# Gate statistics read two heads at once in a post-norm attention and expert layer

## Chip, cores and metric
One core of one Trainium2 chip. The metric is device time of one execution in microseconds (us), the median over runs.

## What is computed
The layer takes 16 sequences of 512 tokens with 256 channels (4 heads of 64). It is a delta-rule attention, a residual with layer norm, and a mixture of 8 experts with a second residual and norm. The change lies in the gate of the attention. Four paths (a short and a long causal filter of v, the delta rule's output, and v itself) are weighed per token and head, and the gate sees the mean and variance of each path over each head's 64 channels:

```python
paths = (short, longp, delta, v)
def stats(p):
    m = p.mean(-1)
    va = p.var(-1)
    return jnp.stack([m, va], -1).reshape(B, L, H * 2)
gate_in = jnp.concatenate([hidden_states] + [stats(p) for p in paths], -1)
hmid = jax.nn.gelu(gate_in @ gate_w1.T + gate_b1, approximate=False)
```

## The kernel before
The program has three parts. The first makes v and its two filtered forms and writes them to memory. The second, `delta_and_gate`, works through eight pairs of sequences; pair i has 8 tiles of 128 tokens (`PT`), four of each sequence (`TPB`). The third sorts tokens to experts and computes these. Pair 0 and the last two pairs are written out, pairs 1 to 5 are a loop.

Every engine has its own instruction list, and semaphores order them. Within a step, work of three pairs is interleaved: the recurrence of pair i (`recur`), the projections, norms and triangular solve of pair i + 1 (`stage1b`, `solver`, `merge`), and the output projection, layer norm and routing of pair i - 1 (`add_out`, `row_stats`, `choose`, `place`). Where PE would sit idle, `spin` gives it filler matmuls (L763) whose results nobody reads.

On DVE (VectorE) a step runs so:

- `recur`: the statistics of v (`bn(q, 2)` for four tiles), then four recurrence steps, among them convolution taps (L1459), state updates (L1592, L1594), outputs (L1599), residuals (L1578), and the statistics of the other paths as their rows come: `bn(s, k)` with s the tile and k the path (0 short, 1 long, 2 v, 3 delta). One `bn` handles tile s of both sequences: eight `bn_stats` (L1566), one for each head, each of 64 columns. Between the output of step 1 and the state update of step 2 stands `bn(0, 0)`.
- `stage1b`: norms (L1465, which waits for PE's turn L759), scaled keys, `late_rows` (five `bn`), taps, `choose`, the second norm, then `stats` (L1669 to L1683), the nine closing instructions that make mean and variance from the halves, and split them in a rounded high part and a low part for the matmul; then `place`.
- `solver`: 60 dependent instructions over z, and a transposed copy of its result (L1533).
- `merge_and_mix`: the softmax of the gate (L1691 to L1714; L1701 waits for ACT's exponentials, L1357), the weighing of the paths (L1723, L1724, L1725, each 1024 columns), one set of taps, and the merges of the solved blocks (L1538).

A `bn_stats` leaves six numbers: count, mean and sum of squared deviations of the columns with even index, and the same three of those with odd index. They stand in `bnst`; `f[..., 1]`, `f[..., 2]` are mean and squared sum of the even half, `f[..., 4]`, `f[..., 5]` of the odd half.

Around this, on the other engines: PE turns the closed statistics (L1005) and runs the gate (L1015, L1018), then the products of pair i + 1 (L806), fillers, the projection (L745) and the merges (L882, L898 and on). SP writes the solver's result z and its transposed copy to memory (L603, L605) and loads back two blocks (L609). ACT's queue loads three blocks of z (L1340) and two of the transposed copy (L1344), behind its own copies of PE's products. When ACT's L1344 has landed, POOL (GpSimd) masks the 128x4096 matrix `at_t` in place (L698), and afterwards waits for the next pair.

Of the kernel before, what the change touches and what calls it, by code (L numbers as in the profile page):

```python
# [24 lines left out]
F32R = mybir.dt.float32r  # L25
# [3 lines left out]
ALU = mybir.AluOpType  # L29
# [3 lines left out]
P = 128  # L33
BATCH, SEQ, D = 16, 512, 256
HEADS, DH = 4, 64
# [3 lines left out]
CH = D // P  # L39
PAIRS = BATCH // 2  # L40
PT = 2 * TPB
# [8 lines left out]
def need(eng, sem, value):  # L50

    if isinstance(value, int) and value <= 0:
        return
    eng.wait_ge(sem, value)
# [349 lines left out]
STATS = 32  # L404
LANE = 32
PATHS = 4
# [19 lines left out]
def delta_and_gate(nc, t, keep):  # L426

    with ExitStack() as ctx:
        def sb(name, shape, dt=F32):
            return ctx.enter_context(nc.sbuf_tensor("B_" + name, shape, dt))  # L430
# [4 lines left out]
        def sem(name):  # L435
            return ctx.enter_context(nc.semaphore("B_" + name))
# [33 lines left out]
        xg_own = sb("xg", [P, CH, SEQ])  # L470
        sh = sb("sh", [P, 2, TPB, D]); lo = sb("lo", [P, 2, TPB, D]); x1, slot_u = keep["x1"], keep["slot_u"]
        hid = sb("hid", [P, HID_CH, SEQ])
        bnst = sb("bn", [P, PT, PATHS, HEADS, 6]); dm = sb("dm", [P, PT, STATS // 2]); gst = sb("gst", [P, PT, 3, STATS])
        st_t = sb("st_t", [3 * STATS, SEQ], F32R)
        lg = sb("lg", [P, UNITS, PATHS]); s32 = sb("s32", [P, UNITS]); r32 = sb("r32", [P, UNITS])
        o_t = sb("o_t", [P, 2, CH, SEQ])
# [34 lines left out]
        st_dve, st_turned, st_kept = sem("stats_dve"), sem("stats_turned"), sem("stats_kept")  # L511
# [15 lines left out]
        POOL_C = 14 + 4 + 6  # L527
        SOLVE = 2 * (BLK - 2)
        FILLS = 6
        LN, RT, ST = 8, 13, 10  # L530
        tails = (TR, B3)
        top2, m_acc = keep["top2"], keep["m_acc"]

# [3 lines left out]
        with nc.Block() as block:  # L537
# [892 lines left out]
            def _(dve):  # L1430
                V = nc.vector
# [16 lines left out]
                low = slice(2 * STATS, 3 * STATS)  # L1448
# [30 lines left out]
                def stage1b(p, last=None, first=False):  # L1479
# [32 lines left out]
                    if not first:  # L1512
                        stats(p - 1)
# [46 lines left out]
                def bn(s, k):  # L1560

                    for b in range(2):
                        n_ = b * TPB + s
                        src = (sh[:, b, s], lo[:, b, s], v_tok[:, n_], delta[:, n_])[k]
                        for h in range(HEADS):
                            w = V.bn_stats(bnst[:, n_, (0, 1, 3, 2)[k], h, :], src[:, h * DH:(h + 1) * DH])  # L1566
                    return w

                def recur(i, has_prev, has_next):
# [34 lines left out]
                    for q in range(TPB):  # L1604
                        bn(q, 2)
# [4 lines left out]
                    if has_prev:  # L1610
                        add_out(i - 1, 0)
                        row_stats(i - 1, 0)
                        dve.wait_ge(r_out, 4 * i + 1)
                    else:
                        dve.wait_ge(r_out, 4 * i + 1)
                        bn(0, 3)

                    residual(1)
                    if has_prev:
                        bn(0, 3)  # L1620
# [41 lines left out]

                def stats(i):
                    f = bnst[:].rearrange("p t k h s -> p t (k h) s")
                    g = gst[:, :, 1].rearrange("p t (a s) -> p t a s", s=2)
                    c = ST * i
                    dve.wait_ge(st_dve, c + 1)
                    need(dve, st_turned, 2 * i)
                    V.tensor_tensor(g[:, :, :, 0], f[:, :, :, 1], f[:, :, :, 4], ALU.add).then_inc(st_dve, 1)  # L1669
                    V.tensor_tensor(dm[:], f[:, :, :, 1], f[:, :, :, 4], ALU.subtract).then_inc(st_dve, 1)  # L1670
                    V.tensor_tensor(g[:, :, :, 1], f[:, :, :, 2], f[:, :, :, 5], ALU.add).then_inc(st_dve, 1)
                    dve.wait_ge(st_dve, c + 4)
                    V.scalar_tensor_tensor(dm[:], dm[:], 0.25, dm[:], ALU.mult, ALU.mult).then_inc(st_dve, 1)
                    V.tensor_scalar(g[:, :, :, 0], g[:, :, :, 0], 0.5, None, ALU.mult).then_inc(st_dve, 1)
                    dve.wait_ge(st_dve, c + 6)
                    V.scalar_tensor_tensor(g[:, :, :, 1], g[:, :, :, 1], 1.0 / DH, dm[:], ALU.mult,
                                           ALU.add).then_inc(st_dve, 1)

                    dve.wait_ge(st_dve, c + 7)
                    V.tensor_copy(gst[:, :, 0].bitcast(F32R), gst[:, :, 1]).then_inc(st_dve, 1)  # L1680
                    dve.wait_ge(st_dve, c + 8)
                    V.tensor_tensor(gst[:, :, 1], gst[:, :, 1], gst[:, :, 0], ALU.subtract).then_inc(st_dve, 1)
                    V.tensor_copy(gst[:, :, 2], gst[:, :, 0]).then_inc(st_dve, 1)  # L1683

                def softmax(i):
# [186 lines left out]
                def step(i, has_prev, has_next, has_after):  # L1872
                    recur(i, has_prev, has_next)
                    if has_next:
                        stage1b(i + 1, i - 1 if has_prev else None)
                        solver(i + 1)
                    else:
                        choose(i - 1)
                        stats(i)
                        place(i - 1)  # L1880
                    merge_and_mix(i, has_next, has_after)
# [469 lines left out]
def post_norm_layer(nc, t):  # L2351

    t = dict(t)
    for name, shape in (
        ("v_d", (TOKENS, D)), ("short_d", (TOKENS, D)), ("long_d", (HEADS, P // 2, 2 * TILES * DH)), ("x1_d", (TOKENS, D)),
        ("scr_a", (NBLK, BLK, UNITS, BLK)), ("scr_x", (P, BLK, BLK)), ("scr_xt", (P, BLK, BLK)),

        ("xs_d", (SPARE + EXTRA * P, ROW)), ("y_d", (TOPK * TOKENS + (NEXP + EXTRA) * P, D)),
    ):
        t[name] = nc.dram_tensor(name, shape, F32, kind="Internal").ap()  # L2360
    conv_and_fir(nc, t)
    with ExitStack() as ctx:
        def sb(name, shape, dt=F32):
            return ctx.enter_context(nc.sbuf_tensor(name, shape, dt))

        area = sb("area", [P, 3 * UNITS * P])
        wgu = area[:, 0:NEXP * CH * GU].rearrange("p (e c n) -> p e c n", e=NEXP, c=CH)
        wd = area[:, NEXP * CH * GU:NEXP * CH * (GU + D)].rearrange("p (e c n) -> p e c n", e=NEXP, c=CH)
        keep = {
            "area": area, "wgu": wgu, "wg": wgu[:, :, :, 0:D], "wu": wgu[:, :, :, D:GU], "wd": wd,  # L2370
            "experts_in": ctx.enter_context(nc.semaphore("experts_in")),

            "x1": sb("x1", [P, 2, TPB, ROW]), "slot_u": sb("slot_u", [P, PT * TOPK], U32),

            "top2": sb("top2", [P, TILES * TOPK]), "m_acc": sb("m_acc", [P, NEXP], BF16),
        }
        delta_and_gate(nc, t, keep)
        experts_and_combine(nc, t, keep)
# [41 lines left out]
```

## Time and profile before

| what | us |
|---|---|
| median of the runs | 1926.37 |
| another run | 1919.24 |
| the profiled execution | 1926.54 |
| its span, first to last instruction | 1924.80 |
| PE busy | 1521.7 |
| DVE busy | 1351.6 |
| ACT busy | 951.2 |
| POOL busy | 437.7 |

Between the span and the execution's own time lie 1.74 us outside the program's instructions. Times in the rows below count from the span's start. A row of a timeline gives the start, the length of the run of like instructions, engine, line and operation, what is written and read, how many instructions ("x4"), and in brackets how long the engine sat idle before it and what ended that.

### The profile page before, as it was taken

How to read it: one execution, taken by the hardware profiler on the slowest of the kernel's cores; microseconds unless marked ns; L12 is line 12 of the kernel's file. 1: busy time of each engine (PE TensorE's matmuls, PEld its weight loads, DVE VectorE, ACT ScalarE, POOL GpSimd, SP SyncE). 2: the span in 40 equal slices, each digit the busy share in tenths (PEclk: the TensorE clock that was granted, in tenths of full speed). 3: DMA queues.
4: the chain of work that ended last, by engine and by line, in shares of the span. 5: the costliest groups of instructions: out<-in, count | busy, mean ns of one | idle time of the engine just before them, and what ended most of it. 6: DMA issues, size and time to landing. Idle time of an engine off the chain costs nothing. (4 is left out here: it accounts for less than half of the span.)

```text
span 1924.8 us, 40883 instructions
## 1 busy us (share of the span) xinstructions
PE 1521.7 (79%) x12507; PEld 1127.7 (59%) x12508; DVE 1351.6 (70%) x3875; ACT 951.2 (49%) x1990; POOL 437.7 (23%) x473
## 2 busy tenths in 40 slices
PE   6776075879999999999999999997535999999800
PEld 3446044746747747657657567476234888888700
DVE  7996055778788887887887887886446455554488
ACT  6771160355455554654654555551442555555434
POOL 6783200000030030040030120300314333333300
PEclk9997595988999999999999999988757999999955
DMA  6548832022243153233333342333614633333295
GB/s 203 187 163 241 188 67 53 12 70 70 79 117 94 55 131 100 56 109 99 81 85 99 97 112 77 76 90 87 198 66 138 199 105 102 102 105 100 80 372 195
DMA packets 297373, 224.36 MB, mean 117 GB/s; under 512 B 173472, under 2 KB 265632, under 8 KB 296960
## 3 DMA queue, kind: packets, MB, share of 16 engines
q1 hardware_dynamic: 225600, 158.84, 29.2%
q0 software_dynamic: 15232, 43.53, 6.3%
q10 hardware_dynamic: 56384, 19.93, 4.4%
q8 instruction: 95, 1.56, 0.4%
q14 instruction: 62, 0.51, 0.1%
HBM read 130.42 MB, written 91.82 MB: 115 GB/s over the span
## 5 line engine op out<-in xcount | busy, mean ns | idle before, releaser
L2035 POOL DMA_INDIRECT y_d<-C_yb,C_dest x136 | 131.7, 968 | 234.9 <-ACT C_yb L2146 232.5
L1459 DVE SCALAR_TENSOR_TENSOR B_conv<-B_ps_x,B_cw,B_conv 128x511 f32<-128x511 f32 (+2 forms) x192 | 143.3, 747 | 42.6 <-ACT B_conv L1177 37.6
L688 POOL MEMSET B_z<- 128x256 f32 (+4 forms) x40 | 6.3, 215 | 716.7 <-DMA B_z<-scr_a 716.7
L422 POOL DMA_INDIRECT xs_d<-x,slot_u x128 | 133.3, 1042 | 134.0 <-DVE m_acc L1861 97.2
L2265 DVE TENSOR_TENSOR C_av<-C_sg,C_ps_g 128x256 f32<-128x256 f32 x136 | 57.3, 421 | 94.9 <-ACT C_sg L2140 94.9
L1177 ACT ACTIVATE B_conv<-B_ps_x,B_cw 128x512 f32<-128x512 f32 x64 | 43.8, 685 | 161.3 <-PE B_ps_x L745 159.8
L745 PE MATMUL B_ps_x<-B_xa,B_wk 128*128 128x512 f32 x128 | 68.2, 660 | 67.4 <-DVE B_sel L1451 44.8
L2069 PE MATMUL C_ps_g<-C_w_high,C_xt_high 128*128 x272 | 120.0, 441 | 0.3 <-issue 0.3
L2277 DVE TENSOR_TENSOR C_avt_low<-C_ps_a,C_avt_high 128x256 fp32r<-128x256 f32 x136 | 57.8, 425 | 84.4 <-ACT C_avt_high L2135 84.4
L2069 PE MATMUL C_ps_g<-C_w_high,C_xt_low 128*128 x272 | 108.2, 398 | 0.0
L2069 PE MATMUL C_ps_g<-C_w_low,C_xt_high 128*128 x272 | 107.4, 395 | 0.0
L2140 ACT ACTIVATE C_sg<-C_ps_g 128x256 f32<-128x256 f32 x136 | 52.4, 385 | 108.4 <-PE C_ps_g L2069 108.3
L763 PE MATMUL B_ps_x<-B_wo,B_ident 128*128 128x512 f32 x182 | 91.4, 642 | 0.0
L1526 DVE TENSOR_TENSOR B_zt<-B_z 128x30 f32<-128x30 f32 (+14 forms) x240 | 80.1, 334 | 12.0 <-DMA B_z<-scr_a 2.7
L1529 DVE TENSOR_TENSOR B_z<-B_z,B_zt 128x30 f32<-128x30 f32 (+14 forms) x240 | 79.8, 333 | 8.2
L2069 PE MATMUL C_ps_y<-C_w_high,C_avt_high 128*128 x272 | 79.9, 294 | 4.2 <-DVE C_avt_low L2277 4.1
L355 DVE SCALAR_TENSOR_TENSOR A_work<-A_ps_x,A_cw,A_work 128x511 f32<-128x511 f32 (+2 forms) x96 | 71.6, 746 | 16.5 <-ACT A_work L308 14.1
L2146 ACT ACTIVATE C_yb<-C_ps_y 128x256 f32<-128x256 f32 x136 | 52.3, 385 | 62.0 <-PE C_ps_y L2069 58.0
L1320 ACT ACTIVATE B_hid<-B_ps_x,B_b 128x512 f32<-128x512 f32 x64 | 43.9, 688 | 71.4 <-PE B_ps_x L1018 71.3
L2057 PE MATMUL C_ps_x<-C_ident,C_xb 128*128 128x128 f32 x272 | 52.7, 276 | 31.4 <-DMA C_xb<-xs_d 31.4
L745 PEld LDWEIGHTS B_ps_x<-B_xa,B_wk 128*128 128x128 f32 x128 | 23.7, 204 | 90.9 <-issue 67.8
L937 PEld LDWEIGHTS B_ps_b<-B_ru,area 128*128 128x128 f32 x512 | 66.5, 207 | 17.4 <-issue 11.7
(333 smaller groups left out, 4366.0 us busy)
## 6 DMA issues: line engine op xcount, KB each, us to landing
C_xb<-xs_d SPq DMA_DIRECT2D x136, 132.0 KB, 2.1
C_w_high<-y_d SPq DMA_DIRECT2D x12, 1024.0 KB, 14.0
A_band<-fir_long POOLq DMA_DIRECT2D x32, 256.0 KB, 5.4
A_work<-xT SPq DMA_DIRECT2D x16, 512.0 KB, 5.0
v_d<-A_v_tok SPq DMA_DIRECT2D x16, 512.0 KB, 3.5
short_d<-A_sh_tok SPq DMA_DIRECT2D x16, 512.0 KB, 3.2
B_xa<-xT SPq DMA_DIRECT2D x8, 1024.0 KB, 5.8
B_v_tok<-v_d SPq DMA_DIRECT2D x8, 1024.0 KB, 5.7
```

Source lines behind the costliest of these rows:

```text
L355: nc.vector.scalar_tensor_tensor(conv[:, n % 2, k:], ps_x[n % 2][:, :SEQ - k], cw[:, n % CH, 3 - k:4 - k], conv[:, n % 2, k:], ALU.mult, A ...
L422: pool.indirect_dma_start(t["xs_d"][:, :], bass.IndirectOffsetOnAxis(ap=slot_u[:, c:c + 1], axis=0), x1[:, b, j, :], None).then_inc(done, 16)
L745: i = mm(X[g % 2][:], w[:, c, m * P:(m + 1) * P], xa[:, c, b * SEQ:(b + 1) * SEQ], start=c == 0, stop=c == CH - 1)
L763: mm(bank[:], ident[:], wo[:].rearrange("p c n -> p (c n)"), start=True, stop=True)
L937: w = mm(B2[:, c * DH:(c + 1) * DH], mt[:, (b * TPB + s) * HEADS + h, :], r_sb[:, b, h, :], start=True, stop=True)
L1459: V.scalar_tensor_tensor(conv[:, g % 2, k:], X[g % 2][:, :SEQ - k], cw[:, g // 4, gg % CH, 3 - k:4 - k], conv[:, g % 2, k:], ALU.mult, ALU ...
L1526: V.tensor_tensor(zt[:, 0:left, 0:j], z[:, j + 1:, j:j + 1].to_broadcast([P, left, j]), z[:, j:j + 1, 0:j].to_broadcast([P, left, j]), ALU ...
L1529: V.tensor_tensor(z[:, j + 1:, 0:j], z[:, j + 1:, 0:j], zt[:, 0:left, 0:j], ALU.add).then_inc(solve, 1)
L2035: pool.indirect_dma_start(t["y_d"][:, :], bass.IndirectOffsetOnAxis(ap=dest[:, q:q + 1], axis=0), yb[:, u], None).then_inc(y_out[u], 16)
L2069: w = mm(out, left[lp][:, u, c, :], right[rp][:, bass.ds(e, 1), c, :], start=n_ == 0, stop=n_ == CH * len(PRODUCTS) - 1)
L2265: V.tensor_tensor(av[:, u], sg[:, u], ps_g[u][:, D:GU], ALU.mult).then_inc(act_ok, 1)
L2277: V.tensor_tensor(flat(avt[1]), ps_a[u][:, 0:D], flat(avt[0]), ALU.subtract).then_inc(a_low, 1)
```

## The change
One `bn_stats` now reads two heads (128 columns) through a pattern that takes a column of the first head, then the same column of the second, and so on. The columns with even index are then the first head and those with odd index the second, and the six numbers are those of two heads. `bnst` keeps three numbers for each head. The closing needs no joining of halves: it rounds mean and variance into the high part, and takes the low part as the difference.

```diff
-        bnst = sb("bn", [P, PT, PATHS, HEADS, 6]); dm = sb("dm", [P, PT, STATS // 2]); gst = sb("gst", [P, PT, 3, STATS])
+        bnst = sb("bn", [P, PT, PATHS, HEADS, 3]); gst = sb("gst", [P, PT, 3, STATS])
...
-        LN, RT, ST = 8, 13, 10
+        LN, RT, ST = 8, 13, 6
...
-                        for h in range(HEADS):
-                            w = V.bn_stats(bnst[:, n_, (0, 1, 3, 2)[k], h, :], src[:, h * DH:(h + 1) * DH])
+                        for m in range(CH):
+                            out = bnst[:, n_, (0, 1, 3, 2)[k], 2 * m:2 * m + 2, :].rearrange("p h s -> p (h s)")
+                            w = V.bn_stats(out, src[:, m * P:(m + 1) * P].rearrange("p (h d) -> p d h", h=2))
...
                     f = bnst[:].rearrange("p t k h s -> p t (k h) s")
-                    g = gst[:, :, 1].rearrange("p t (a s) -> p t a s", s=2)
+                    part = lambda k: gst[:, :, k].rearrange("p t (a s) -> p t a s", s=2)
+                    high, low = part(0), part(1)
                     c = ST * i
                     dve.wait_ge(st_dve, c + 1)
                     need(dve, st_turned, 2 * i)
-                    V.tensor_tensor(g[:, :, :, 0], f[:, :, :, 1], f[:, :, :, 4], ALU.add).then_inc(st_dve, 1)
-                    V.tensor_tensor(dm[:], f[:, :, :, 1], f[:, :, :, 4], ALU.subtract).then_inc(st_dve, 1)
-                    V.tensor_tensor(g[:, :, :, 1], f[:, :, :, 2], f[:, :, :, 5], ALU.add).then_inc(st_dve, 1)
-                    dve.wait_ge(st_dve, c + 4)
-                    V.scalar_tensor_tensor(dm[:], dm[:], 0.25, dm[:], ALU.mult, ALU.mult).then_inc(st_dve, 1)
-                    V.tensor_scalar(g[:, :, :, 0], g[:, :, :, 0], 0.5, None, ALU.mult).then_inc(st_dve, 1)
-                    dve.wait_ge(st_dve, c + 6)
-                    V.scalar_tensor_tensor(g[:, :, :, 1], g[:, :, :, 1], 1.0 / DH, dm[:], ALU.mult,
-                                           ALU.add).then_inc(st_dve, 1)
-
-                    dve.wait_ge(st_dve, c + 7)
-                    V.tensor_copy(gst[:, :, 0].bitcast(F32R), gst[:, :, 1]).then_inc(st_dve, 1)
-                    dve.wait_ge(st_dve, c + 8)
-                    V.tensor_tensor(gst[:, :, 1], gst[:, :, 1], gst[:, :, 0], ALU.subtract).then_inc(st_dve, 1)
+                    V.tensor_copy(high[:, :, :, 0].bitcast(F32R), f[:, :, :, 1]).then_inc(st_dve, 1)
+                    V.tensor_scalar(high[:, :, :, 1].bitcast(F32R), f[:, :, :, 2], 1.0 / DH, None,
+                                    ALU.mult).then_inc(st_dve, 1)
+                    dve.wait_ge(st_dve, c + 3)
+                    V.tensor_tensor(low[:, :, :, 0], f[:, :, :, 1], high[:, :, :, 0], ALU.subtract).then_inc(st_dve, 1)
+                    V.scalar_tensor_tensor(low[:, :, :, 1], f[:, :, :, 2], 1.0 / DH, high[:, :, :, 1], ALU.mult,
+                                           ALU.subtract).then_inc(st_dve, 1)
                     V.tensor_copy(gst[:, :, 2], gst[:, :, 0]).then_inc(st_dve, 1)
```

On DVE, in the loop, the closing instructions stood so before, between the second norm and `place` (L1850); rows that only make the value a wait compares with are left out:

```order
L1669 TENSOR_TENSOR B_gst<-B_bn 128x8x16
L1670 TENSOR_TENSOR B_dm<-B_bn 128x128
L1671 TENSOR_TENSOR B_gst<-B_bn 128x8x16
L1673 SCALAR_TENSOR_TENSOR B_dm<-B_dm 128x128
L1674 TENSOR_SCALAR B_gst<-B_gst 128x8x16
L1676 SCALAR_TENSOR_TENSOR B_gst<-B_gst,B_dm 128x8x16
L1680 CAST B_gst<-B_gst 128x8x32
L1682 TENSOR_TENSOR B_gst<-B_gst 128x8x32
L1683 COPY B_gst<-B_gst 128x8x32
L1850 TENSOR_TENSOR B_rk<-B_ps_small,B_base 128x64
```

The same place on DVE with the change, whose lines are numbered a little lower:

```order
L1671 CAST B_gst<-B_bn 128x8x16
L1672 TENSOR_SCALAR B_gst<-B_bn 128x8x16
L1675 TENSOR_TENSOR B_gst<-B_bn,B_gst 128x8x16
L1676 SCALAR_TENSOR_TENSOR B_gst<-B_bn,B_gst 128x8x16
L1678 COPY B_gst<-B_gst 128x8x32
L1845 TENSOR_TENSOR B_rk<-B_ps_small,B_base 128x64
```

Four instructions are gone in front of `place` and the solver. Each run of eight `bn_stats` is now a run of four at the same place, and nothing else changes its place on any engine.

## Rows read from the trace of the kernel before

**Rows 1.** Windows, pair 3: length, busy us of PE to POOL, clock, DMA share, GB/s.
```profile
748.94:883.99 135.05, 125.59 (x1165) 87.76 (x1164) 111.93 (x349) 74.07 (x144) 20.81 (x23) 0.97 0.35 94
```
**Rows 2.** Timeline of DVE, pair 3 (one row from pair 4).
```profile
748.94 4.16 DVE L1566 BATCH_NORM_STATS2 B_bn<-B_v_tok 128x6 f32<-128x64 f32 x32 [1.74 <-issue]
...
755.40 2.32 DVE L1459 SCALAR_TENSOR_TENSOR B_conv<-B_ps_x,B_cw,B_conv 128x511 f32<-128x511 f32 x3 [1.53 <-ACT B_conv L1177]
...
759.54 1.41 DVE L1797 BATCH_NORM_STATS2 B_lbn<-x 128x6 f32<-128x256 f32 x4
...
817.80 0.31 DVE L1669 TENSOR_TENSOR B_gst<-B_bn 128x128 f32<-128x128 f32 x1
...
820.62 0.22 DVE L1850 TENSOR_TENSOR B_rk<-B_ps_small,B_base 128x64 f32<-128x64 f32 x1
...
844.61 1.07 DVE L1533 COPY B_zt<-B_z 128x1024 f32<-128x1024 f32 x1
...
883.99 4.15 DVE L1566 BATCH_NORM_STATS2 B_bn<-B_v_tok 128x6 f32<-128x64 f32 x32 [1.74 <-issue]
```
**Rows 3.** Timeline of PE, pairs 3 and 4.
```profile
781.62 1.86 PE L946 MATMUL B_ps_b<-B_s_bd,B_k_t 128*128 128x128 f32 x8 [1.15 <-DVE B_s_bd L1592]
...
817.19 0.30 PE L759 MATMUL B_ps_small<-B_ident,B_nr 128*128 128x128 f32 x1
...
818.26 2.82 PE L763 MATMUL B_ps_b<-B_wo,B_ident 128*128 128x512 f32 x6
...
820.92 0.60 PE L1005 MATMUL B_ps_turn<-B_ident,B_gst 128*96 128x128 f32 x4
...
953.82 0.30 PE L759 MATMUL B_ps_small<-B_ident,B_nr 128*128 128x128 f32 x1
```
**Rows 4.** Timelines of SP, ACT, POOL and DVE around the mask in pair 3.
```profile
848.55 1.52 SPq L609 DMA_DIRECT2D area<-scr_xt  x2
...
848.13 0.31 ACTq L1340 DMA_DIRECT2D B_xf<-scr_x  x1
...
856.25 3.90 POOL L698 TENSOR_SCALAR_AFFINE_SELECT area<-area 128x4096 f32<-128x4096 f32 x1 [12.74 <-DMA area<-scr_xt]
...
850.57 0.29 DVE L1701 TENSOR_REDUCE B_s<-B_lg 128x32 f32<-128x128 f32 x1 [3.72 <-ACT B_lg L1357]
...
855.24 1.22 DVE L1725 TENSOR_TENSOR B_sh<-B_sh,B_lg 128x1024 f32<-128x1024 f32 x1
```
**Rows 5.** The same timelines in pair 0, and one row of PE.
```profile
430.85 0.93 SPq L609 DMA_DIRECT2D area<-scr_xt  x2
...
434.37 0.93 ACTq L1340 DMA_DIRECT2D B_xf<-scr_x  x2
...
440.15 4.22 POOL L698 TENSOR_SCALAR_AFFINE_SELECT area<-area 128x4096 f32<-128x4096 f32 x1 [34.91 <-DMA area<-scr_xt]
...
437.06 0.29 DVE L1701 TENSOR_REDUCE B_s<-B_lg 128x32 f32<-128x128 f32 x1 [4.89 <-ACT B_lg L1357]
...
440.60 4.85 DVE L1724 TENSOR_TENSOR B_delta<-B_delta,B_lg 128x1024 f32<-128x1024 f32 x1
...
474.01 4.14 DVE L1566 BATCH_NORM_STATS2 B_bn<-B_v_tok 128x6 f32<-128x64 f32 x32
...
450.26 3.28 PE L898 MATMUL B_ps_b<-B_z,B_xf 32*32 32x32 f32 x128 [3.84 <-DVE B_z L1538]
```
**Rows 6.** Timelines of SP, ACT and POOL in pair 6.
```profile
1256.25 0.93 SPq L609 DMA_DIRECT2D area<-scr_xt  x2
...
1256.41 0.93 ACTq L1340 DMA_DIRECT2D B_xf<-scr_x  x2
...
1263.70 3.83 POOL L698 TENSOR_SCALAR_AFFINE_SELECT area<-area 128x4096 f32<-128x4096 f32 x1 [12.16 <-DMA area<-scr_xt]
```
**Rows 7.** Timeline of PE, pair 0 and the last pair.
```profile
405.04 1.09 PE L1005 MATMUL B_ps_turn<-B_ident,B_gst 128*96 128x128 f32 x4 [3.04 <-DVE B_gst L1683]
...
1348.21 1.06 PE L1005 MATMUL B_ps_turn<-B_ident,B_gst 128*96 128x128 f32 x4 [2.60 <-DVE B_rk L1850]
```

## The prediction

> **What bounds the kernel now.** I read the windows by stage first, then the timelines of DVE and PE over one pair of sequences from the loop, then those of SP, ACT and POOL around the place where a wait changes hands. The statistics are made only between 341 and 1348 us, where eight pairs are worked through; pairs 1 to 5 are the loop. One of them takes 135 us, of which PE is busy 125.6, DVE 111.9 and ACT 74.1 [rows 1]. No engine bounds the pair alone: PE is kept full by filler matmuls, and DVE, PE and ACT release each other in turn. From one turn of the norms on PE (L759) to the next it takes 953.82 - 817.19 = 136.63 us [rows 3]. So 1 us of DVE work is worth 1 us only where PE waits for DVE, and the change has to be placed stretch by stretch.
>
> **One bn_stats.** Thirty-two of 64 columns take 4.16 us, 0.130 each; four of 256 columns take 1.41, 0.353 each [rows 2]. The trace has none of 128 columns and none that reads two heads interleaved. By a line through the two, 128 columns cost 0.204. Bounds: 0.130, if an instruction cost the same whatever its length, and 0.353, if the interleaved read halved the rate. I take 0.204, because a copy on DVE that reads 1024 elements across a stride takes 1.07 us, some 1 ns per element [rows 2]: the stride costs nothing there. A pair then has 64 x 0.204 = 13.1 us in place of 128 x 0.130 = 16.6. DVE saves 3.6 us per pair, break-even being 0.26 for one.
>
> **Where these 3.6 us lie.** The 32 over v_tok at the start save 0.9, but the taps behind them wait 1.53 us for ACT's L1177 [rows 2], which does not depend on DVE: nothing, unless they grew by over 1.5. The rows of tile 0 of the short path (eight instructions, four after) stand directly in front of the third state update, for which PE waits 1.15 us at L946 [rows 3]: 8 x 0.130 - 4 x 0.204 = 0.22 us come through, in pairs 1 to 6. Of the rest, the late rows (40 instructions, 20 after) save 5.2 - 4.1 = 1.12 us, but PE reaches L759 from its fillers without a wait [rows 3], so DVE only waits longer for PE: nothing in pairs 0 to 6. The remaining ones stand in front of waits for PE: nothing.
>
> **The closing instructions.** Nine take 820.62 - 817.80 = 2.82 us [rows 2]. Five at the same mean would take 1.57; three of the four waits of DVE on its own results go too, and the inputs are read at a stride. I take a saving of 1.5 us, between 1.0 and 1.8. In pair 0, PE's turn of the statistics (L1005) waits 3.04 us for exactly these: -1.5. In the last pair, which has no fillers and no solver, L1005 waits 2.60 us at the end of a DVE chain that holds the late rows too (the row names L1850, which follows L1683 at once) [rows 7]: -1.12 - 1.5 = -2.62. In pairs 1 to 6 the gate gains nothing: six filler matmuls end as L1005 begins, and no wait stands in front of it [rows 3]. What does move there is the solver behind them, which starts and ends 1.5 us earlier, and with it SP's transfers of its result (L603 to L609). PE's merges (L882) may start on them sooner, but what they feed is DVE's own chain from L1701 on, and that begins when ACT has made the exponentials, behind the gate. So nothing comes from there.
>
> **What the earlier transfers set off.** In pair 3 SP's two loads (L609) start at 848.55, amid ACT's loads of the same kind, which start at 848.13; when all have landed POOL masks (L698) at 856.25, 8.12 us after ACT began [rows 4]. In pair 0 SP was 3.52 us ahead of ACT and POOL followed 440.15 - 434.37 = 5.78 us after ACT's start [rows 5]; in pair 6 SP led by 0.16 and it took 7.29 [rows 6]. ACT's start hangs on PE's last products, not on DVE. With the solver 1.5 us earlier SP leads by 1.08, and a line between pairs 6 and 0 gives 7.29 - (0.92 / 3.36) x 1.51 = 6.88 us, with 5.78 and 7.29 as bounds. Now DVE: its third weighing (L1725) starts 855.24 - 848.13 = 7.11 us after ACT's first load [rows 4]. Before the change POOL comes behind that start, and falls beside DVE work on PSUM. In pair 0 POOL came just ahead of L1724, which took 4.85 us where one of that size takes 1.22 [rows 4, 5]: DVE stood still until POOL was done. With 6.88 against 7.11 I expect that in pairs 1 to 5 too; in pairs 0 and 6 it is there already.
>
> The Trainium skill (SBUF — State Buffer, section Who interferes with whom) has the rule for this: a DVE instruction with two SBUF inputs and a GpSimd instruction that reads SBUF exclude each other for a whole instruction, whichever came first. The trace agrees, with the 4.85 us of pair 0; by the rule alone the change would cost 3.6 us wherever POOL comes first.
>
> The price is read from pair 0, which has the same order of work and fillers. There the stretch from L1701 to the first bn_stats is 474.01 - 437.06 = 36.95 us, with 3.84 us of waiting on PE at L898 and a slower PE behind it [rows 5]. In the loop add the 1.74 us that DVE takes at its end [rows 2]. The blocked pair is then 33.38 (L759 to L1701: 850.57 - 817.19) + 36.95 + 1.74 + 68.25 (first bn_stats to L759: 817.19 - 748.94) - 0.22 = 140.10 us [rows 2 to 5], against 136.63: +3.47, times five +17.35. (68.25 belongs to a pair that comes late out of the merges, as a blocked one does; pair 4, which comes early, takes 953.82 - 883.99 = 69.83.) The least price is that of the stall alone, 4.85 - 1.22 = 3.63 on top of pair 3's 883.99 - 850.57 = 33.42: 33.38 + 33.42 + 3.63 + 68.25 - 0.22 = 138.46 us, or 1.83.
>
> **Sum.** -1.5 (pair 0) - 2.62 (last pair) - 0.22 (pair 6) + 17.35 = +13.0 us on the profiled execution's 1926.54, which is the median's 1926.37 but for 0.2: 1939.5 us.
>
> **Rivals.**
> *POOL stays behind L1725.* For it: only 0.23 us decide, the line rests on two pairs, and a solver that is less than 1.0 us earlier would not do it. Against: everything between the bounds 5.78 and 7.11 blocks. Then -1.5 - 2.62 - 6 x 0.22 = -5.4: 1921 us, faster than before. A little more could come from PE's clock: behind the 1.15 us wait L946 took 1.86 us [rows 3], and a wait of 0.93 may keep it up.
> *The interleaved read halves the rate.* Place: every bn_stats, at 0.353; it decides above 0.26. The tile 0 rows then cost 4 x 0.149 = 0.6 more than forecast in six pairs, 3.6 in all; the late rows 20 x 0.353 = 7.06, 1.86 more than before, in seven pairs, in which taps and squares behind them are as late, 13; and 3 in the last. On top of the block: 1959 us. Against it stands the strided copy; for it, that no row shows bn_stats with such a read.
> *PE's fillers hide it all, and POOL blocks in some pairs only.* Two of five blocked: 1921 + 2 x 3.7 = 1928 us. It lies between and I count it half with each of the first two.
>
> **How the numbers follow.** POOL blocks DVE in three to five pairs: 0.60, from 1926 (three at the least price) to 1947 (five, the longest stall). It does not: 0.29, from 1914 to 1925. The halved rate: 0.07. Anything else, 0.04. Runs of the same kernel differ by 7 us (1919.24 and 1926.37), and 2% of 1926, 38.5 us, is about what a measurement of this kernel can tell from no change. The range 1915 to 1947 holds nearly all of the first case and most of the second; the likeliest one's own is 1926 to 1947. Both lie within 2%, and so does the third: faster by over 2% 0.02, same 0.94, slower 0.04 for a halved rate with slower PE stretches besides.
>
> **What would show it.** 512 bn_stats that follow each other at 0.2 us; five closing instructions in 1.3 us; no wait for SP's loads where the merges begin; POOL's mask 5.8 to 7.1 us after ACT's first load, and the successor of L1724 or L1725 at 4.85 us in the loop. I am wrong if POOL still comes behind L1725's start, if a blocked pair's period stays near 136.6, or if a bn_stats takes over 0.26.

## The result, and the profile after

The change made the kernel faster: 1909.49 us, median of 14 runs, beside 1925.97 us for 14 runs of the kernel before. One run of the kernel before (2399 us) and two of the run with the blocking mask below (2730 and 8335 us) stand far outside the others and are left out of the ratios. The ratio of the change is 0.9921, 95% interval 0.9907 to 0.9935: about 15 us, inside the 2% that I had called no change, but on the other side of my forecast (1939.5 us) and below my range (1915).

The profiled execution took 1906.44 us (span 1904.70), 20.1 less than that of before. Starts of some matmuls in the two timelines of PE show where it went (differences are those since the row above):

| place on PE | before | after | difference |
|---|---|---|---|
| first L946 of pair 0 | 346.95 | 347.57 | +0.62 |
| L1041, end of the gate in pair 0 | 428.91 | 426.37 | -3.16 |
| second L759 in pair 1 | 544.08 | 540.21 | -1.33 |
| second L759 in pair 6, five periods on | 1225.32 | 1210.90 | -10.55 |
| first L946 of the last pair | 1307.22 | 1291.19 | -1.61 |
| L1041 in the last pair | 1370.88 | 1351.40 | -3.45 |
| end of the span | 1924.80 | 1904.70 | -0.62 |

Half of it lies in the loop, where I had expected a loss, or at best 0.22 us a pair: a period fell from 136.25 to 134.14 us on the mean. The window of the same pair as in [rows 1], one of those that happen to be as long as before, shows PE as busy and DVE 5.3 us less:

```profile
741.37:876.43 135.06, 125.32 (x1177) 87.53 (x1177) 106.61 (x281) 74.86 (x146) 21.27 (x23) 0.98 0.35 94
```

The changed instructions cost about what I had taken. In DVE's timeline of the changed kernel, pair 3, 16 `bn_stats` follow each other at 0.20 us, and the closing takes 811.21 - 810.18 = 1.03 us where it took 2.82 [rows 2], 1.79 less (I had taken 1.5, at most 1.8):

```profile
741.37 3.23 DVE L1567 BATCH_NORM_STATS2 B_bn<-B_v_tok 128x6 f32<-128x128 f32 x16 [2.03 <-issue]
...
810.18 0.17 DVE L1671 CAST B_gst<-B_bn 128x128 fp32r<-128x128 f32 x1
810.26 0.24 DVE L1672 TENSOR_SCALAR B_gst<-B_bn 128x128 fp32r<-128x128 f32 x1
810.54 0.33 DVE L1675 TENSOR_TENSOR B_gst<-B_bn,B_gst 128x128 f32<-128x128 f32 x1
810.78 0.31 DVE L1676 SCALAR_TENSOR_TENSOR B_gst<-B_bn,B_gst 128x128 f32<-128x128 f32 x1
811.01 0.28 DVE L1678 COPY B_gst<-B_gst 128x256 f32<-128x256 f32 x1
811.21 0.22 DVE L1845 TENSOR_TENSOR B_rk<-B_ps_small,B_base 128x64 f32<-128x64 f32 x1
```

In PE's timeline the turn of the statistics waits 1.57 us less in pair 0 and in the last pair [rows 7]:

```profile
402.78 1.09 PE L1005 MATMUL B_ps_turn<-B_ident,B_gst 128*96 128x128 f32 x4 [1.47 <-DVE B_gst L1678]
...
1329.20 1.06 PE L1005 MATMUL B_ps_turn<-B_ident,B_gst 128*96 128x128 f32 x4 [1.03 <-DVE B_rk L1845]
```

Two things in the loop are not as forecast. First, PE's wait at the third state update fell from 1.15 [rows 3] to 0.55 us, not to 0.93, and L946 behind it runs at full rate. PE's timeline, pairs 3 and 4:

```profile
774.75 1.16 PE L946 MATMUL B_ps_b<-B_s_bd,B_k_t 128*128 128x128 f32 x8 [0.55 <-DVE B_s_bd L1593]
...
809.57 0.30 PE L759 MATMUL B_ps_small<-B_ident,B_nr 128*128 128x128 f32 x1
...
943.38 0.30 PE L759 MATMUL B_ps_small<-B_ident,B_nr 128*128 128x128 f32 x1
```

Windows of 1 us (columns as in [rows 1], the granted clock third from the end) show the clock behind that wait, first in the kernel before, from within its L946 on:

```profile
782.00:783.00 1.00, 1.00 (x6) 1.00 (x6) 0.29 (x1) 1.00 (x3) 0.00 (x0) 0.50 0.00 0
783.00:784.00 1.00, 1.00 (x7) 1.00 (x6) 0.49 (x1) 1.00 (x3) 0.00 (x0) 0.50 0.00 0
784.00:785.00 1.00, 1.00 (x7) 1.00 (x7) 0.97 (x4) 0.98 (x2) 0.00 (x0) 0.50 0.00 0
```

and the same place after the change:

```profile
775.00:776.00 1.00, 1.00 (x11) 1.00 (x11) 0.47 (x2) 1.00 (x3) 0.00 (x0) 1.00 0.00 0
776.00:777.00 1.00, 1.00 (x9) 0.84 (x8) 0.97 (x2) 1.00 (x3) 0.00 (x0) 1.00 0.00 0
```

0.50 is the lower of PE's two levels, 1.2 GHz. The clock costs time in L946 and in the eight matmuls behind it, L952, here in PE's timelines of pair 3, before and then after:

```profile
783.27 1.92 PE L952 MATMUL B_ps_b<-B_s_bd,B_q_t 128*128 128x128 f32 x8
```
```profile
775.75 1.06 PE L952 MATMUL B_ps_b<-B_s_bd,B_q_t 128*128 128x128 f32 x8
```

From L946's start to the end of L952 it took 785.19 - 781.62 = 3.57 us before and 776.81 - 774.75 = 2.06 after: 1.51 less. With the 0.60 us of the wait that is 2.11 us a pair, as much as the mean period fell (136.25 - 134.14). That it agrees to the hundredth is chance, as the changed kernel's single periods lie between 132.64 and 135.27.

By windows of 0.5 us from 480 to 1190, PE stood at the lower level in 13 stretches, some 50 us in all, before, and in 5 stretches, some 24 us, after. Gone are the stretches behind L946 (one in each pair) and behind the first merge, L882, in pairs 2, 4 and 5, where the eight fillers had taken up to 4.74 us. These fillers in PE's timelines of the two kernels, pair 2, before and then after:

```profile
721.74 4.74 PE L763 MATMUL B_ps_x<-B_wo,B_ident 128*128 128x512 f32 x8
```
```profile
713.78 3.70 PE L763 MATMUL B_ps_x<-B_wo,B_ident 128*128 128x512 f32 x8
```

Second, POOL's mask did not come ahead of the third weighing (now L1720). SP led ACT by 1.17 us in pair 3, a little more than I had said, yet POOL came 848.03 - 840.50 = 7.53 us after ACT's first load, 0.42 behind L1720's start, and L1720 took its 1.22 us ([rows 4] for the same timelines before):

```profile
839.33 0.94 SPq L609 DMA_DIRECT2D area<-scr_xt  x2
840.50 0.31 ACTq L1340 DMA_DIRECT2D B_xf<-scr_x  x1
...
847.61 1.22 DVE L1720 TENSOR_TENSOR B_sh<-B_sh,B_lg 128x1024 f32<-128x1024 f32 x1
848.03 4.49 POOL L698 TENSOR_SCALAR_AFFINE_SELECT area<-area 128x4096 f32<-128x4096 f32 x1 [13.65 <-DMA area<-scr_xt]
```

### The profile page after: what moved, and what is told of

Same layout as the page of the kernel before. It is cut to its first block and busy times, and to the rows that moved or that the text cites. A ratio compares the mean times of both kernels' runs of the same rounds, so it can differ in the third digit from the quotient of the medians.

```text
span 1904.7 us, 40324 instructions
## 1 busy us (share of the span) xinstructions
PE 1505.6 (79%) x12507; PEld 1116.1 (59%) x12508; DVE 1307.8 (69%) x3331; ACT 947.7 (50%) x1990; POOL 444.9 (23%) x473
## 5 line engine op out<-in xcount | busy, mean ns | idle before, releaser
L763 PE MATMUL B_ps_x<-B_wo,B_ident 128*128 128x512 f32 x182 | 87.4, 619 | 0.0
L937 PE MATMUL B_ps_b<-B_ru,area 128*128 128x64 f32 x512 | 68.3, 292 | 12.2 <-DVE area L1538 10.0
```

The source lines that it names most:

```text
L763: mm(bank[:], ident[:], wo[:].rearrange("p c n -> p (c n)"), start=True, stop=True)
L937: w = mm(B2[:, c * DH:(c + 1) * DH], mt[:, (b * TPB + s) * HEADS + h, :], r_sb[:, b, h, :], start=True, stop=True)
```

## The experiments

My first theory of the loop's gain was PE's clock, kept at L946 by the shorter `bn_stats` and behind L882 by the earlier solver. The rival was that every microsecond that DVE saves brings its share.

### One half of the change at a time

The closing alone: the runs of `bn_stats` get back their old length.

```diff
                         for m in range(CH):
...
+                        if b == 0:
+                            V.bn_stats(spare[:, 4 * s + k], src[:, m * P:(m + 1) * P].rearrange("p (h d) -> p d h", h=2))
```

> The changed kernel with one spare bn_stats of 128 columns more in each run of four, so that a run costs about 1.02 us, as before the change (1.04), and only the shorter closing is left. Theory (the gain of the loop is PE's clock, kept behind two of its waits): the closing brings about 1.6 us in pair 0 and 1.6 in the last pair, a solver 1.7 us earlier, so that PE waits at L882 under 0.8 us and the eight fillers behind it take 3.70 us in pairs 2, 4, 5 and 6 (4.7 before the change), some 4 us together, and no stalled weighing in pair 6 (1.6). The wait at the third state update (L946) goes to 0.75 to 1.1 us; if L946 then takes 1.86 us, the loop gets nothing there: 9 us faster than before the change, 1917 us. Rival (each us that DVE saves brings its share): 1.7 of the 5 us saved in a pair, so a third of the gain of 15 us, 1921 us. In pair 0 and the last pair the late rows' 1.1 us are lost in both.

The shorter `bn_stats` alone: the closing gets back its old length.

```diff
+                    for n_ in range(5):
+                        V.bn_stats(spare[:, n_], v_tok[:, n_])
                     V.tensor_tensor(low[:, :, :, 0], f[:, :, :, 1], high[:, :, :, 0], ALU.subtract).then_inc(st_dve, 1)
```

> The changed kernel with five spare bn_stats of 256 columns (0.353 us each, 1.77 together) in the closing, in front of the low parts, so that the closing takes as long as before the change (2.82 us) and only the shorter runs of bn_stats are left. Theory (PE's clock): PE's wait at L946 stays at 0.55 us and L946 at 1.16 us in pairs 1 to 6, some 1.8 us a pair or 11 in all; PE's waits at L882 go back to 0.5 to 1.1 us with fillers of 4.7 us behind them in some pairs; pair 0 and the last pair keep 1.1 us each: 13 us faster than before the change, 1913 us. Rival (each us that DVE saves brings its share): two thirds of 15 us, 1916 us, with gains spread over the pair and not at L946. If closing and bn each brought their part by itself, the two runs' gains would add up to 15 us or so.

Measured: closing alone 1910.22 us, ratio 0.9934 (0.9906 to 0.9962); `bn_stats` alone 1910.54 us, 0.9918 (0.9893 to 0.9943). Each half brings nearly the whole gain, so the rival falls, and so does the adding up that I had asked for. The closing alone could not shorten what stands in front of L946; still PE waited only 0.74 us there, and the clock stayed up, as its timeline shows in pair 3:

```profile
772.90 1.16 PE L946 MATMUL B_ps_b<-B_s_bd,B_k_t 128*128 128x128 f32 x8 [0.74 <-DVE B_s_bd L1595]
```

From 1.15 to 0.74 is 0.41 us, and nearly all of it is a gap of 0.36 us that DVE's timeline of the kernel before shows in pairs 1 to 5 in front of the state update; the profile names no releaser for it:

```profile
780.70 0.87 DVE L1592 TENSOR_TENSOR B_s_bd<-B_s_bd,B_ps_b 64x256 f32<-64x256 f32 x2 [0.36 <-issue]
```

No other kernel of this study has it, the changed one included. Of the 0.60 us by which the change shortened the wait, 0.24 are then tile 0's rows (I had said 0.22). Pair 6, which has no such gap in either kernel, shows as much: its wait is 0.63 us before and 0.40 after.

The closing-alone run also holds the case of my forecast, in pair 4. SP led by 1.48 us, POOL came after 6.74, ahead of the third weighing, and that took 4.85 us; the pair's period was 138.91 us where the three before it took 133.31 to 134.86. The timelines of SP, ACT, POOL and DVE:

```profile
971.70 0.93 SPq L609 DMA_DIRECT2D area<-scr_xt  x2
973.18 0.31 ACTq L1340 DMA_DIRECT2D B_xf<-scr_x  x1
...
979.92 4.15 POOL L698 TENSOR_SCALAR_AFFINE_SELECT area<-area 128x4096 f32<-128x4096 f32 x1 [13.28 <-DMA area<-scr_xt]
980.29 4.85 DVE L1722 TENSOR_TENSOR B_sh<-B_sh,B_lg 128x1024 f32<-128x1024 f32 x1
```

### The wait at L946, longer and gone

```diff
                     bn(0, 0)
+                    for n_ in range(3):
+                        V.bn_stats(spare[:, n_], sh[:, 0, 0, 0:P].rearrange("p (h d) -> p d h", h=2))
```

> The changed kernel with three spare bn_stats of 128 columns (0.61 us) behind the four over tile 0 of the short path, in front of the third state update. PE's wait at L946 goes from 0.55 to 1.16 us, where it was before the change. Theory (the clock falls behind a wait of this length): L946 takes 1.86 us again, L952 1.9, in pairs 1 to 6, so 0.6 + 1.5 us a pair, 12 us slower than the changed kernel, 1922 us. Rival (the wait counts by its length only, and the clock falls for other reasons): 0.6 us a pair, 3.7 us slower, 1913 us, L946 still 1.16 us.

Measured: 1916.27 us, 0.9945 (0.9923 to 0.9968). The wait was 1.14 us as meant, but the clock fell behind it in two of the five pairs of the loop and stayed up in three. PE's timeline, pairs 2 and 3:

```profile
638.84 1.16 PE L946 MATMUL B_ps_b<-B_s_bd,B_k_t 128*128 128x128 f32 x8 [1.14 <-DVE B_s_bd L1593]
...
772.73 1.69 PE L946 MATMUL B_ps_b<-B_s_bd,B_k_t 128*128 128x128 f32 x8 [1.14 <-DVE B_s_bd L1593]
```

So a wait of this length can bring the clock down and need not; what decides it I have not found. The time of this run is no clean price of the wait either, as its profiled execution also had a blocked pair in the loop (pair 5, 141.64 us). The Trainium skill (TensorE: Matmul & The Clock Gate, section HAM oscillation — how this bites in real kernels) describes a loop that waits some 3 to 5 us for a transfer between groups of matmuls, and in which every next group starts at the lower rate. The waits here are shorter, 1.15 us, and yet each of the five in the loop of the kernel before has such a stretch behind it; with 1.14 us in this run it is two of five.

In the kernel before, the same eight instructions moved to where nothing waits for them:

```diff
-                    bn(0, 0)
                     if has_next:
                         taps_of(i + 1, 3)
...
                     bn(0, 1)
+                    bn(0, 0)
                     bn(1, 0)
```

> The kernel before the change, with the eight bn_stats over tile 0 of the short path moved from in front of the third state update to behind the next residual; nothing is made cheaper. PE's wait at L946 goes from 1.15 to about 0.1 us. Theory (wait and clock at L946 are the larger part of the gain): L946 takes 1.1 us, what follows runs fast too, and 2 us a pair come out in pairs 1 to 6, where ACT's copies (L1391) hold PE next: 12 us faster than before, 1914 us. Rival (the gain comes from the time that DVE saves, or from PE's clock elsewhere): under 3 us, 1923 to 1926 us.

Measured: 1911.07 us, 0.9924 (0.9895 to 0.9952), with nothing made cheaper: as much as the whole change. L946 takes 1.16 us without a wait, and a period of the loop 132.72 to 133.27 us.

The same move in the changed kernel:

> The changed kernel with the bn_stats over tile 0 of the short path behind the next residual, as in the run with the kernel before. PE's wait at L946 goes from 0.55 us to 0. Theory (what the change gains in the loop is the clock at L946 and after L882, and that is regained already): only the wait itself is left, at most 0.55 us in six pairs, and ACT's copies take a part of it: 1906 to 1909 us, about the same as the kernel before with the same move and the same as the changed kernel. Rival (two changes add up): another 15 us, 1895 us.

Measured: 1909.21 us, 0.9919 (0.9891 to 0.9947): the two do not add up, as the theory said. The profiled execution had a blocked pair (pair 4, 140.62 us beside 133.61 to 134.48).

### Copies that do nothing

What remained was whether the 0.36 us belong to the work or to the place of the state update in DVE's list. Eight, sixteen and 24 copies of one column stand where DVE waits for ACT anyway (in the changed kernel 24 make up for the `bn_stats` that are gone between the loop's start and the state update):

```diff
                     for q in range(TPB):
                         bn(q, 2)
+                    if has_prev:
+                        for n_ in range(8):
+                            V.tensor_copy(pad[:, n_:n_ + 1], v_tok[:, 0, n_:n_ + 1])
```

> The kernel before the change with eight copies of one column behind the statistics of v, where DVE waits 1.53 us for ACT's taps: about 0.6 us that nothing waits for, and the instructions behind them stand eight places later in DVE's list. Theory (the 0.36 us for which DVE stood in front of the third state update, with no wait that the profile shows, belong to where that instruction stands in the list): the gap is gone or elsewhere, PE's wait at L946 is 0.8 us, L946 takes 1.16 us as in the runs with the closing alone, and 12 to 15 us are gained by copies that do nothing, 1912 us. Rival (it belongs to the work in front of it): the gap stays, wait 1.15 us, L946 1.86 us, 1926 us.

> The same with sixteen copies (about 1.2 us, still inside the wait of 1.53 us). Theory: the gap depends on the place, so it may stand here and not with eight copies, or the other way round; where it is gone the time is 1912 us, where it stays 1926 us. Rival: 1926 us with the gap, as with eight.

> The changed kernel with 24 such copies at the same place, which puts the third state update of the loop as many instructions behind the loop's start as before the change. Theory (place in the list): the gap of 0.36 us is back, PE's wait at L946 is 0.91 us, and part of the gain may go: 1909 to 1920 us. Rival (the work in front of it): no gap, wait 0.55 us, 1909 to 1911 us.

Measured: the kernel before with 8 copies 1915.90 us, 0.9951 (0.9929 to 0.9974), with 16 copies 1916.32 us, 0.9945 (0.9925 to 0.9966); the changed kernel with 24 copies 1908.44 us, 0.9911 (0.9876 to 0.9946). Added work that nobody needs makes the kernel before 9 to 11 us faster. With 8 copies, DVE's timeline of pair 2 goes from the scale of the norm to the state update without a gap:

```profile
643.29 0.17 DVE L1812 SCALAR_TENSOR_TENSOR B_shift<-B_mv,B_rstd 128x8 f32<-128x8 f32 x1
643.46 0.87 DVE L1592 TENSOR_TENSOR B_s_bd<-B_s_bd,B_ps_b 64x256 f32<-64x256 f32 x2
```

and PE's shows a wait of 0.78 us and the clock kept:

```profile
644.38 1.16 PE L946 MATMUL B_ps_b<-B_s_bd,B_k_t 128*128 128x128 f32 x8 [0.78 <-DVE B_s_bd L1592]
```

So the gap does not come from the cost of the statistics. That it comes from the place in the list is not shown: with 24 copies the place behind the loop's start is the old one, and the gap did not return. The place counted from the start of the whole list is not the old one, as pair 0 got no copies; that was not tried. The Trainium skill (Runtime: NRT & Kernel Launch, section Instruction fetch mechanics) says that an engine's instructions arrive in blocks and that crossing a block's end is mostly hidden; whether the gap is such a crossing no run here shows.

The stretches at the lower clock behind L882 are nearly gone too: none is left with 8 copies, and one, in pair 5, with 16. Nothing starts the solver earlier there, so the second half of my first theory, the clock kept behind L882 by the earlier solver, does not explain them.

### The mask, made to block

```diff
-                    pool.wait_ge(mt_in[1], 32 * (p + 1))
+                    if i is None:
+                        pool.wait_ge(mt_in[1], 32 * (p + 1))
+                    else:
+                        pool.wait_ge(mix[0], 7 * i + 1)
```

> The changed kernel, but POOL's mask waits for the first weighing (L1718) in place of ACT's loads, so that it starts ahead of the third weighing (L1720) in pairs 1 to 6. This is the case that the prediction took for the likeliest. If its price is right, L1720 takes 4.85 us in place of 1.22 and a pair 3.47 us more (1.83 at the least), so with pair 6 some 19 us: 1929 us. By the one blocked pair of the loop in the closing_alone run (138.91 us where its neighbours took 133.3 to 134.9) it is 4 to 5 us a pair, 1934 us. Rival (the stall is hidden, since PE waits for nothing of it): within 3 us of the changed kernel, 1910 to 1912 us.

Measured: 1935.70 us, median of eight runs, ratio 1.0067 (1.0038 to 1.0097). Every pair has its stalled weighing, and PE waits for what follows it, where the same merge in the changed kernel (L898) takes 2.21 us without a wait (timelines of POOL, DVE and PE, pair 3):

```profile
855.59 4.69 POOL L701 TENSOR_SCALAR_AFFINE_SELECT area<-area 128x4096 f32<-128x4096 f32 x1 [12.63 <-DVE B_lo L1721]
856.50 4.85 DVE L1723 TENSOR_TENSOR B_sh<-B_sh,B_lg 128x1024 f32<-128x1024 f32 x1
...
865.03 3.49 PE L901 MATMUL B_ps_b<-B_z,B_xf 32*32 32x32 f32 x128 [3.76 <-DVE B_z L1541]
```

From the first `bn_stats` over v_tok of pair 1 (469.38) to that of pair 6 (1168.88) it took 139.9 us a pair; I had forecast 140.10 for a blocked pair, as 3.47 more than an unblocked one. The changed kernel's five took 134.35 (471.50 to 1143.25). The price is 5.5 us a pair, more than forecast, and the rival that hides it falls.

### The mask, moved out of the way

Early, at SP's write of the transposed copy:

```diff
-                    pool.wait_ge(mt_in[1], 32 * (p + 1))
+                    pool.wait_ge(xt_out, 16 * (p + 1))
```

> The changed kernel, but POOL's mask waits for SP's write of the transposed copy in place of ACT's loads, so that it runs some 7 us earlier, while DVE waits 4.9 us for ACT's exponentials. Theory (a weighing that starts while POOL masks stands still; elsewhere the mask costs nothing): no weighing at 4.85 us in pair 0, no 3.42 us in pair 6, 3.5 and 2 us less, 1904 us, and the runs lie closer together, since no pair of the loop can block. Rival (the mask only moves the stall to the small instructions of the softmax): one of these takes 2 to 4 us, and the time stays at 1908 to 1912 us.

Measured: 1910.29 us, 0.9938 (0.9912 to 0.9963). The rival was right in kind. The mask started later than I had meant, as it still waits for ACT's copies (L1247), and met a small instruction of the softmax, which took 1.82 us in place of 0.29. A period of the loop took 136.50 us on the mean, against 134.14 in the changed kernel, which took back what pair 0 gained (timelines of POOL and DVE, pair 3):

```profile
842.57 3.83 POOL L698 TENSOR_SCALAR_AFFINE_SELECT area<-area 128x4096 f32<-128x4096 f32 x1 [7.08 <-ACT area L1247]
...
844.72 1.82 DVE L1700 TENSOR_TENSOR B_lg<-B_lg,B_r 128x128 f32<-128x128 f32 x1
```

With tile 0's move besides:

> The changed kernel with both moves, POOL's mask behind SP's write of the transposed copy and tile 0's bn_stats behind the next residual. If the two act in different places they add up: 5.5 us from pairs 0 and 6 and up to 3 from the loop, 1901 us, and no blocked pair.

Measured: 1910.28 us, 0.9935 (0.9913 to 0.9957). No weighing stood still for 4.85 us, but nothing was gained, and nothing added up.

Late, behind the third weighing:

```diff
                     pool.wait_ge(at_kept, 8 * (p + 1))
+                    if i is not None:
+                        pool.wait_ge(mixd, 4 * i + 1)
```

> The changed kernel, but POOL's mask waits for the third weighing (L1720) besides ACT's loads, so that in no pair can it start ahead of one of the first three weighings; it then runs beside taps and copies that read PSUM. Theory (the stall is worth its time where DVE feeds the merges): pair 0 loses its 4.85 us weighing and PE its wait of 3.83 us at L898, pair 6 may still stand still for 2 to 3 us, no pair of the loop can block: 4 us less than the changed kernel, 1905 us, and runs that lie closer together than its 1904 to 1916. Rival (PE's clock takes it back, as it falls elsewhere): 1909 us.

> The changed kernel with the late mask and with tile 0's bn_stats behind the next residual. If a pair that is not blocked takes 133.6 to 134.5 us, as four of the five did in the run with that move alone (and one blocked pair 140.6), the loop takes 670 us, and pair 0 gains 4: 1901 to 1905 us. Rival: no difference to the late mask alone.

> The kernel before the change with the same two moves, and nothing made cheaper. By the run with tile 0's move alone (1911 us) and 4 to 6 us for the stalled weighings of pairs 0 and 6: 1906 us. What then still separates it from the changed kernel with both moves is what the cheaper statistics are worth by themselves: by the theory the closing's 1.6 us and the late rows' 1.1 us in pair 0 and in the last pair, 5 us; by the rival (the shorter DVE work brings the clock) 10 us or more.

Measured: late mask 1906.56 us, 0.9896 (0.9877 to 0.9915), and six runs within 2.6 us where the changed kernel's 14 spread over 11; with tile 0's move 1901.80 us, 0.9877 (0.9855 to 0.9898), the fastest of all, clear of both kernels; the kernel before with both moves 1907.05 us, 0.9895 (0.9872 to 0.9918). In the fastest, pair 0 no longer waits at the second merge (3.84 us at L898 in [rows 5]), and in pair 6 an addition still stands still, as no taps lie between it and the weighings (PE's timeline, then those of POOL and DVE):

```profile
444.08 2.21 PE L900 MATMUL B_ps_b<-B_z,B_xf 32*32 32x32 f32 x128 [0.20 <-DVE B_z L1540]
```
```profile
1248.24 3.83 POOL L700 TENSOR_SCALAR_AFFINE_SELECT area<-area 128x4096 f32<-128x4096 f32 x1 [15.40 <-DVE B_sh L1722]
1249.37 3.78 DVE L1726 TENSOR_TENSOR B_lo<-B_lo,B_delta 128x1024 f32<-128x1024 f32 x1
```

With gap, clock and mask out of the way on both sides, what is left to the cheaper statistics is the difference of these two kernels: 1907.05 - 1901.80 = 5.25 us by the medians, 3.6 by the means. It is hardly clear of the noise, as the six runs of each overlap (1900.04 to 1908.96 and 1899.59 to 1906.20). In the two profiled executions the changed kernel was 4.6 us longer over the five periods of the loop (134.50 against 133.57 each) and 8.7 us shorter outside them.

## Why the prediction was wrong

**One bn_stats: right.** 0.20 us, against 0.204, so the runs show no price for the interleaved read.

**The closing and the last pair: right, a little small.** Pair 0's L1005 waits 1.57 us less (1.5); in the last pair, from its first L946 to L1005, 40.99 us became 38.01, 2.98 less (2.62).

**Late rows hidden in pairs 0 to 6: wrong in pair 0.** There the second L759 came 1.30 us earlier against the first L946: PE waits there for ACT (L1200, 1.03 us), which had waited for DVE's taps behind the late rows, and not for the end of a filler as in pair 3. The closing alone left this stretch at 54.25 us of 54.57, the shorter `bn_stats` alone brought it to 53.27, as the whole change did (53.27).

**The third state update, 0.22 us in pairs 1 to 6: the step that failed on the faster side.** The wait fell by 0.60, of which 0.36 are the gap that only the old list had, and the clock behind it was worth 1.51 more. I had named the clock ("a wait of 0.93 may keep it up") and given it no microsecond. The padded runs price gap and clock together at 9 to 11 us.

**POOL comes ahead of L1725: the step that failed on the slower side, with a chance of 0.60.** That a mask which starts first makes the weighing stand still was right to a tenth of a microsecond: in the 70 pairs of the ten profiled runs in which the mask was left where it was, each mask that started ahead of the third weighing stopped it or the one before, down to 0.02 us ahead, and none that started later did. The Trainium skill (SBUF — State Buffer, section Who interferes with whom) states that of a DVE instruction with two SBUF inputs and a GpSimd instruction that reads SBUF the one that starts first keeps the other out. The trace agrees, and the other way round too: a mask that starts within the weighing takes longer itself, 4.49 us in pair 3 of the changed kernel, 0.42 behind the weighing's start, against 3.83 in pair 2 of the kernel before, 1.20 behind.

Wrong was the line for POOL's start. Its slope, 1.51 / 3.36 = 0.45 us a microsecond of lead, was good: over the 50 loop pairs of the ten runs it is 0.45 too, with a scatter of 0.2 us, as much as the 0.23 that I let decide. Its anchor was pair 6 (7.29 us at a lead of 0.16), which is written out and lies on another line: there the changed kernel took 8.11 us at a lead of 0.84, longer and not shorter. Why is not shown. Anchored on pair 3's own 8.12 us at -0.42 [rows 4], a lead of 1.08 gives 8.12 - 0.45 x 1.50 = 7.45, behind 7.11; measured were 7.46 to 8.17 us in pairs 1 to 5, at leads of 0.31 to 1.17. Five pairs of other runs, at leads of 1.44 to 1.48, fell to 6.74 to 7.49, and three of them blocked.

The price was mis-sized as well: +3.47 forecast, 5.5 measured. That the level came out (140.10 and 139.9) is luck. In the run with the blocking mask the stretch from the softmax (L1701 before the change) to the next pair took 39.8 us on the mean where I had 36.95 + 1.74 = 38.7, and the one from there to L759, in which the clock is now kept behind L946, 66.7 where I had 68.0.

**Pair 6: "it is there already".** POOL came 8.11 us after ACT and missed L1720; an addition took 3.42 us instead, and the pair gained 1.61.

**The sum.** The rival that keeps POOL behind gave -5.4 us. By the profiled executions the direct terms are 1.57 + 1.30 (pair 0) + 2.98 (last pair) + 6 x 0.24 = 7.3 us; the comparison with gap, clock and mask out of the way gave 5.25, too noisy to tell the two apart. What the sum lacked is gap and clock, some 10 us, and the late rows of pair 0. That 1926 - 5.4 - 10 = 1910.6 comes so near to 1909.49 is in part luck.

## What to carry to other kernels

Where PE waits a microsecond for another engine once in every turn of a loop, price the clock behind that wait beside the wait itself, and try first to move work out from in front of it: moving eight instructions gave as much here as halving all of them. Before a gain is credited to a cheaper instruction, add instructions that do nothing; if the time falls as well, that much of the gain does not come from the instruction's cost. Extrapolate a start time from pairs of the same loop, not from its written-out ends, which need not lie on the same line.

## What the runs showed that I had not expected

- A gap of 0.36 us on DVE without a releaser, in each turn of the loop, that is in no other kernel of this study, neither with more instructions in front of it nor with fewer.
- The same wait of 1.14 us on PE left the clock at 2.4 GHz in three pairs and brought it to 1.2 GHz in two.
- A stall that hangs on a tenth of a microsecond: in the run with the longer wait at L946 a mask 0.05 us ahead of the weighing made it take 4.85 us, and another, 0.08 us behind it, left it at 1.22.
